# The ring of expert weights of a routed decoder, laid out flat with a slot count of its own for each layer

### What is the reference?

```python
# L0f: two of eight, GELU, biases b1 and b2; L2f: the same with silu(a) * g and no biases
logits = h @ Wr                      # (2048, 8)
top_w, top_i = top_k(logits, 2)      # softmax over the two
for e in range(8):
    eo[e] = gelu(h @ W1[e] + b1[e]) @ W2[e] + b2[e]
x = x + sum_k top_w[:, k] * eo[top_i[:, k]]
# L1f: top-1, rank in the expert < 256 or dropped
dispatch[top1, slot] = tokens
out = gelu(dispatch @ wi) @ wo
x = residual + weight * out[top1, slot]
```

### What does the change do?

The ring was three slots of 1408 numbers (4224 on each partition), whatever the layer. Now it is one flat row, as long as the largest layer needs: 4 x 1156 = 4624 in L0f, 4 x 1024 = 4096 in L1f, 3 x 1408 = 4224 in L2f, so 4624 in all, 400 more than before. L0f and L1f have four slots and L2f three; a load of block j in L0f waits for block j-4, four loads instead of three are issued before the first row load, and slots lie 1156 numbers apart there. The buffers allocated after the ring move by 400 numbers.

```diff
--- before.py
+++ after.py
@@ -22,7 +22,7 @@
 QUARTERS = NT // HT
 GROUP = NT * P
 NG = B * S // GROUP
-SLOTS = 3
+SLOTS = {"L0f": 4, "L1f": 4, "L2f": 3}
 ROOMS = 11
 HEADS, HD = 16, 8
 E = 8
@@ -229,7 +229,7 @@
         self.turns = Turns()
         self.small = self.buf("small", [P, max(a + n for a, n, _ in where.values())])
         self.big = {"L1_qkv": self.buf("L1_qkv", big["L1_qkv"])}
-        self.ring = self.buf("expert_ring", [P, SLOTS, big["L2f"][1]])
+        self.ring = self.buf("expert_ring", [P, max(SLOTS[n] * big[n][1] for n in SLOTS)])
         self.row_of = {n: big[n][1] for n in ("L0f", "L1f", "L2f")}
         self.nt, self.own_tiles = NT, slice(0, NT)
         self.h_ready, self.invert_last = None, None
@@ -300,14 +300,19 @@
             sp.dma_start(self.home_dram[n].rearrange("(p t) d -> p t d", t=NT), bcast(self.blank[:, 0:D], 1, NT))\
                 .then_inc(self.blanked[n], 16)
 
+    def expert(self, layer, j):
+
+        row, slot = self.row_of[layer], j % SLOTS[layer]
+        return self.ring[:, slot * row:(slot + 1) * row]
+
     def load_expert(self, sp, layer, e):
 
-        row = self.row_of[layer]
-        sp.dma_start(self.ring[:, e % SLOTS, 0:row], self.dram[layer][e * P:(e + 1) * P]).then_inc(self.slots[layer][e % SLOTS], 16)
+        sp.dma_start(self.expert(layer, e), self.dram[layer][e * P:(e + 1) * P])\
+            .then_inc(self.slots[layer][e % SLOTS[layer]], 16)
 
     def wait_expert(self, pe, layer, e):
 
-        pe.wait_ge(self.slots[layer][e % SLOTS], 16 * (e // SLOTS + 1))
+        pe.wait_ge(self.slots[layer][e % SLOTS[layer]], 16 * (e // SLOTS[layer] + 1))
 
 
 def bcast(ap, dim, n):
@@ -907,7 +912,7 @@
     queries = lambda q: c.q[:, (q % 2) * 512:(q % 2 + 1) * 512]
     keys = lambda q: c.room(2)[:, (q % 2) * 512:(q % 2 + 1) * 512]
     kx = lambda t: c.room(t % 2)
-    ring = c.ring[:].rearrange("p s n -> p (s n)")
+    ring = c.ring
     places = [c.room(k) for k in (3, 4, 5, 8, 9, 10)] + [ring[:, k * 1024:(k + 1) * 1024] for k in range(4)]
     z = lambda t: places[t % len(places)]
     probsT = lambda t: c.room(6 + t % 2)
@@ -1493,7 +1498,7 @@
     act_buf = lambda m: c.room(9)[0:width, (m % 2) * 512:(m % 2 + 1) * 512]
     y = lambda j: c.room(10)[:, (j % 4) * 256:(j % 4 + 1) * 256].rearrange("p (k d) -> p k d", d=D)
     y_back = (c.att, c.hn)
-    ring = lambda j: c.ring[:, j % SLOTS]
+    ring, slots = lambda j: c.expert(n, j), SLOTS[n]
     own = lambda q: slice(HT * q, HT * q + HT)
     given = lambda j: c.returned_before[n][j % 4] + 16 * PER * (j // 4 + 1)
     src = rows(0) if twice else c.h
@@ -1502,14 +1507,14 @@
     @block.sync
     def _(sp):
         def load_routed(j):
-            if j >= SLOTS:
-
-                sp.wait_ge(s.y_ready if n == "L0f" else s.down_ps, j - SLOTS + 1)
+            if j >= slots:
+
+                sp.wait_ge(s.y_ready if n == "L0f" else s.down_ps, j - slots + 1)
             if not capped:
                 at = sp.value_load(c.block_expert[0:1, j:j + 1], min_val=0, max_val=(E - 1) * P)
-                sp.dma_start(ring(j)[:, 0:c.row_of[n]], c.dram[n][bass.DynSlice(at, P)])\
-                    .then_inc(c.slots[n][j % SLOTS], 16)
-            elif j >= SLOTS:
+                sp.dma_start(ring(j), c.dram[n][bass.DynSlice(at, P)])\
+                    .then_inc(c.slots[n][j % slots], 16)
+            elif j >= slots:
                 c.load_expert(sp, n, j)
 
         def row_of_block(j):
@@ -1526,7 +1531,7 @@
 
         if not capped:
             sp.wait_ge(s.block_expert, 1)
-            for j in range(SLOTS):
+            for j in range(slots):
                 load_routed(j)
             sp.wait_ge(s.block_row, 1)
         first = [row_of_block(j) for j in range(3)]
@@ -1923,7 +1928,7 @@
     @block.sync
     def _(sp):
 
-        for e in range(SLOTS):
+        for e in range(SLOTS["L1f"]):
             c.load_expert(sp, "L1f", e)
 
     @block.sync
@@ -2221,7 +2226,7 @@
     spread = lambda q: shaped(c.room(2 + q % 2))
     C = lambda q: shaped(c.room(4 + q % 2))
     CT = lambda q: c.room(6 + 3 * (q % 2))
-    qk = c.ring[:].rearrange("p s n -> p (s n)")[:, 0:4096].rearrange("p (h n) -> p h n", h=H4)
+    qk = c.ring[:, 0:4096].rearrange("p (h n) -> p h n", h=H4)
     qk_of = lambda q: qk[:, :, q * HT * S:(q + 1) * HT * S]
     places = c.room(10)
     stats = places[:, 0:NT * H4 * 6].rearrange("p (t h k) -> p t h k", t=NT, k=6)
@@ -2821,7 +2826,7 @@
         c.returned_before = {n: [32 * sum(len(range(k, used[m], 4)) for m in earlier) for k in range(4)]
                              for n, earlier in (("L0f", ()), ("L1f", ("L0f",)), ("L2f", ("L0f", "L1f")))}
         c.loaded = {"L1_qkv": ctx.enter_context(nc.semaphore("loaded_L1_qkv"))}
-        c.slots = {n: [ctx.enter_context(nc.semaphore(f"slot_{n}_{k}")) for k in range(SLOTS)]
+        c.slots = {n: [ctx.enter_context(nc.semaphore(f"slot_{n}_{k}")) for k in range(SLOTS[n])]
                    for n in ("L0f", "L1f", "L2f")}
         prepare(c, x[0], context[0], small, big)
         for group in groups:
```

### What did one profiled run look like?

One profiled execution on the slowest core, in us unless ns is written; L12 is line 12 of the kernel. 1 busy time (PEld: TensorE's weight loads), 2 busy tenths in 40 slices (PEclk: granted clock), 3 DMA queues, 4 the chain that ended last, 5 costly groups with the idle time before them and its releaser, 6 DMA issues. The chain is left out here.

```text
span 1644.7 us, 35633 instructions
## 1 busy us (share of the span) xinstructions
PE 1194.3 (73%) x14064; PEld 906.3 (55%) x14064; DVE 1058.7 (64%) x2853; ACT 624.9 (38%) x1479; POOL 619.4 (38%) x694
## 2 busy tenths in 40 slices
PE   6982518858999869656688854189947886776978
PEld 5652417746888736545355643078834551463556
DVE  4988611247999847834678598233469956866972
ACT  2641103314777746312455331012214423643533
POOL 3437353432333335444133125723343334424420
PEclk9995559978999879767677765589969857867979
DMA  8900035651000069022000100245510000000000
GB/s 268 155 3 2 13 103 162 184 166 26 3 3 3 3 89 123 2 73 80 0 2 1 27 1 5 83 140 183 165 61 1 1 1 1 2 2 1 2 1 27
DMA packets 72010, 89.13 MB, mean 54 GB/s; under 512 B 5823, under 2 KB 59138, under 8 KB 71200
## 3 DMA queue, kind: packets, MB, share of 16 engines
q1 hardware_dynamic: 65824, 76.89, 19.9%
q0 software_dynamic: 6016, 9.93, 1.7%
HBM read 56.55 MB, written 32.69 MB: 54 GB/s over the span
## 5 line engine op out<-in xcount | busy, mean ns | idle before, releaser
L769 POOL TENSOR_TENSOR arena<-arena,small 128x1024 f32<-128x1024 f32 x80 | 156.4, 1959 | 117.7 <-ACT arena L651 76.0
L380 POOL TENSOR_SCALAR var_eps<-moments 128x1 f32<-128x1 f32 (+1 forms) x136 | 35.8, 263 | 359.2 <-DVE moments L373 359.2
L700 ACT ACTIVATE arena<-arena 128x1024 f32<-128x1024 f32 x80 | 84.7, 1059 | 144.2 <-DVE arena L844 144.1
L566 PE MATMUL ps<-arena,q 64*64 64x512 f32 x640 | 102.3, 712 | 28.7 <-POOL arena L769 13.3
L576 PEld LDWEIGHTS ps<-small,arena 128*128 128x128 f32 x640 | 81.5, 157 | 66.9 <-issue 34.9
L576 PE MATMUL ps<-small,arena 128*128 128x128 f32 x640 | 99.7, 305 | 12.2 <-ACT arena L700 9.9
L725 ACT COPY arena<-ps 128x512 f32<-128x512 f32 x160 | 87.0, 589 | 53.7 <-PE ps L576 53.0
L1608 PEld LDWEIGHTS ps<-expert_ring,arena 128*128 128x128 f32 (+1 forms) x864 | 104.5, 192 | 2.9
L1608 PE MATMUL ps<-expert_ring,arena 128*128 128x128 f32 (+1 forms) x864 | 104.7, 275 | 0.0
L588 PEld LDWEIGHTS ps<-vx,arena 128*64 128x64 f32 x2560 | 89.9, 150 | 15.4 <-issue 11.6
L588 PE MATMUL ps<-vx,arena 128*64 128x18 f32 x2560 | 98.0, 221 | 0.3 <-DVE x L858 0.3
(11 more groups left out here) (363 smaller groups left out, 2912.9 us busy)
## 6 DMA issues: line engine op xcount, KB each, us to landing
expert_ring<-L2f_in SPq DMA_DIRECT2D x23, 704.0 KB, 4.2
expert_ring<-L0f_in SPq DMA_DIRECT2D x23, 578.0 KB
slots_L0f<-blank SPq DMA_DIRECT2D x1, 8385.0 KB, 56.3
slots_L2f<-blank SPq DMA_DIRECT2D x1, 8385.0 KB, 58.3
small<-small_in SPq DMA_DIRECT2D x1, 4231.5 KB, 19.1
expert_ring<-L1f_in SPq DMA_DIRECT2D x8, 512.0 KB
arena<-slots_L0f SPq DMA_DIRECT2D x23, 129.0 KB
arena<-slots_L2f SPq DMA_DIRECT2D x23, 129.0 KB
```

The lines of the kernel that those rows point to most:

```text
L566: last = pe.matmul(c.ps[part(b), m], c.q[part(m), at:at + S], kx(t)[part(m), b * 512:(b + 1) * 512], start=True, stop=True)
L700: act.activation(buf(k), buf(k), ACT.Exp, scale=exp_scale).then_inc(s.probs_ready, 1)
L769: g.tensor_tensor(kx(t).rearrange("p (b h k) -> p b h k", b=2, k=S), bcast(of_tile, 2, HEADS // 2), bcast(bcast(c.w("head_of_row"), 2, S), ...
```

### What were the times without the change?

| what | value |
|---|---|
| time, median of 3 (lowest to highest) | 1642.39 us (1635.13 to 1648.23) |
| the profiled execution: span | 1644.7 us |
| PE, DVE, ACT, POOL busy over the span | 73%, 64%, 38%, 38% |
| L0f, blocks: first and last matmul of `up` | 244.0 and 342.9 us |
| L0f, 260 to 300 us: PE busy, granted clock, DMA share | 34.43 of 40 us, 1.00, 0.61 |
| L1f: waits of PE for expert weights | none |
| L2f (1000 to 1200 us): waits of PE for expert weights | none |
| DMA: one load of 704 KB (L2f), issue to landing | 4.2 us median |

### What happened to the run time?

Faster: a run takes 1.1% less time than it did.

| | before | after |
|---|---|---|
| time, median (lowest to highest), 4 runs each | 1638.76 us (1633.54 to 1648.23) | 1621.20 us (1619.65 to 1622.78) |
| ratio, 95% interval | | 0.9892 (0.9859 to 0.9926) |
| span of the profiled execution | 1644.7 us | 1621.0 us |

The median of before is 1638.76 us here, with one more run than the three that gave 1642.39 us. The change makes the kernel 1.1% faster, 17.6 us by the medians; it was forecast at 7.6 us less, with a range that ended at 1625 us. Some executions of any of these kernels are over 1.5% slower than its fastest; every ratio here leaves them out and compares with the unchanged kernel run beside, so it is not the quotient of two medians of a table.

The account below looks back on a forecast made before the run. TensorE was taken to pace L0f's blocks, waiting last only for expert weights. From 1642.39 us before, -10.1 us of waits and +2.5 us ahead of the loop made -7.6 us: 1635 us, range 1625 to 1646 us, 8 times in 10.

Parts of the forecast that it names:

- the wait for the ring: In L0f's block loop, TensorE waiting for expert weights to land in a slot: 13 waits, 10.1 us, 1.4 us at most.
- All of 10.1 us should go: In L0f's blocks, the fourth slot was to remove TensorE's whole idle time for expert weights, 10.1 us.
- comes back ahead of the loop: Before L0f's first rows, a fourth weight load was to add 2.5 us: 1 us of issue, 1.5 us of shared transfer.
- The strongest way to the other side: Ahead of L0f, fourth issue costs 7 us, transfer 3 more; moved buffers or clock cost a few: about 1646 us.

### Why was the prediction wrong?

**The main cause of the measured time.** In the first routed layer (L0f), TensorE stood still because the weights of the coming block had not landed: with three slots they came 5.25 us after the block that gave up the slot was through, and TensorE had only one block of 3.73 us to work on in that time, 1.5 us too little. A fourth slot gives it a second block, and the 23 blocks go from 102.5 to 87.5 us, 15.0 us less. With four slots in L0f alone the kernel took 0.9893 of the time before; with four in L1f alone 0.9989, and with the flat layout alone 0.9976, neither apart from 1.00, with intervals of some 0.3% to each side.

**Place and mechanism: right.** The prediction placed the effect in the blocks of L0f, at the wait for the ring, and counted L1f and L2f at zero. The experiments bear out the first, and show nothing of L1f and L2f clear of noise. Its account, that three slots leave a load about one block of time between the release of its slot and its use and four about two, holds too: moving one read of 0.57 us out of that span took 5.5 us from the blocks of the same layout (103.1 to 97.6 us), and a fifth slot gave nothing more (87.8 us). With two slots, where the DMA engines were busy for 0.26 of the time and not 0.59, each load still took 3.8 us to land, so it is not their load that TensorE waited for. Their share rose to 0.67 with four slots (255 to 330 us), where the prediction had put 0.75.

**The step that failed first: "All of 10.1 us should go".** The wait for the ring was priced by the idle time of TensorE's matmul rows, 10.1 us. The term was too small; it measured 15.0 us. The idle time of the matmuls leaves out two things. An undisturbed `up` starts before the end that the profile gives the matmuls ahead of it: 0.22 us after `turn` starts (252.10 after 251.88 us). Behind the first wait it starts 1.69 us after (257.30 after 255.61 us), so it is 1.47 us late where the row says 1.30. Over the loop the starts are about 13 us late and not 10.1. And the eight matmuls behind a wait took 1.99 us and not 1.89, 18 times. The row of TensorE's separate weight-load instructions, through which the experts' weights go, was nearer: 14.1 us in 17 waits, in the same view. A second sum was at hand and would have told: 23 blocks of 3.73 us are 86 us, and the blocks took 102.5.

**The step that failed next: 2.5 us that "comes back ahead of the loop".** This was 1 us for the issue of a fourth load and 1.5 us for its transfer, neither worked out from a row, and no run shows either: nothing came back. The prediction took the 7 us between two issues of the sync engine for the price of an issue beside GpSimd's scatter. It was a slow stretch in that one execution: nearly every instruction of the sync engine took about 0.70 us from 218 to 240 us, the reads ahead of the first rows among them. In the kernel before run again, three issues stood 1.15 us apart beside the same scatter. After the change four issues took 3.70 us and the engine then waited 21.1 us for the scatter, so a fourth load has room. From the end of the scatter's last issue to the issue of the first rows it took 1.47 to 1.56 us in all eleven other profiles, with two to five early loads, and 4.45 us only in the profile that the prediction was made from; from there to TensorE's first matmul it was 2.2 to 2.4 us in all twelve.

**The sum again.** With 15.0 us and nothing back the forecast would have been 1642.4 - 15.0 = 1627.4 us, inside the range given. The 6.2 us down to 1621.2 have two parts. 3.6 us are the baseline, most likely by chance: one run of the kernel before more moved its median from 1642.39 to 1638.76 us, and in the later, larger comparisons it was 1639.7 to 1644.0 us. The other 2.6 us have no shown cause. The other kernels with four or five slots in L0f have medians of 1620.7 to 1624.8 us, 15 to 22 us below the unchanged kernel beside them, and their blocks take 86.7 to 87.9 us against 102.5 to 103.7 us with three slots, 15.7 us less by the means. The interval of the ratio, 0.9859 to 0.9926, is 12 to 23 us and holds 15. Outside L0f the stretches differ by up to 10 us from profile to profile of kernels that share that code, so 3 us could not be placed in them; nor is it ruled out that the flat layout gives them, as it took 0.9976 (0.9945 to 1.0008) alone. The prediction gave its own outcome, faster by over 1%, a chance of 0.08.

**The strongest way to the other side** put 7 us of issue and 3 us of transfer ahead of the blocks, and a loss through moved buffers or the granted clock. None came: with the buffers moved and three slots the kernel took 0.9976, and the granted clock was 1.00 in the blocks both before (250 to 340 us) and after (255 to 330 us).

### What carries over to other kernels?

Size a ring from one sum: the time from the last use of a slot to the landing of its next load, plus the part of a block that the order of work puts in between, against the block times that the ring leaves; here 5.25 + 3.73 = 8.98 us against 7.46 with three slots and 11.2 with four, and the fifth was worth nothing. To size what a wait is worth, compare the length of the stretch with the number of blocks times an undisturbed block, or the distances from start to start; the idle time of the matmul row was a third too small here (10.1 of 15.0 us), and that of the weight-load row, where the awaited data is what the weight load reads, was nearer (14.1 us). Where there is no memory for another slot, look at what stands between release and issue: reading the expert's number ahead of the wait took 5.5 us from the blocks with three slots. The kernel took 0.9967 (0.9942 to 0.9992) with it, of which the flat layout that it was built on may be a part.

### What did the runs show of the hardware?

In one of twelve profiles, that of the kernel before, the sync engine ran slow for two stretches, 218 to 240 us and 1054 to 1068 us: register instructions that otherwise take 37 to 296 ns and moves of 29 ns took about 0.70 us each. It delayed the first rows of L0f by 2.9 us (4.45 against 1.56 us). The same kernel run again did not show it, and its cause stays open.

Waits of 5 us for the ring, with two slots, cost more than their length: the eight matmuls behind them took 3.4 to 3.8 us and not 1.89, with a granted clock of 0.50 (263.1 to 266.6 us), and the mean granted clock was 0.81 and not 1.00, so that the blocks took 229.9 us where an undisturbed loop and the waits together make 194. Waits of up to 1.7 us, with three slots, left the granted clock at 1.00.

A load of 578 KB by the sync engine's queue landed 3.8 us after its issue (median) at a DMA share of 0.25 and 3.9 us at 0.58: in this range the load on the DMA engines hardly changed it.
